# A four-layer graph network on one core: the terms of a split message written in their own order, the message read across

### What is the reference?

```python
h = jnp.maximum(_layernorm(x, axis=-1), 0.0)
x = x + _L0_gnn_ref(h, edge_index, L0_gnn_W1, L0_gnn_b1, L0_gnn_W2, L0_gnn_b2)
h = jnp.maximum(_layernorm(x, axis=-1), 0.0)
x = x + _L1_gnn_ref(h, src, dst, edge_weight)
...
# in _L0_gnn_ref
msg_s = coef[:, None] * jnp.einsum('eij,ej->ei', L_sd, xd)
msg_d = coef[:, None] * jnp.einsum('eji,ej->ei', L_sd, xs)
out = x - jnp.zeros_like(x).at[src].add(msg_s) - jnp.zeros_like(x).at[dst].add(msg_d)
...
# in _L1_gnn_ref
xi = x[edge_src]
xj = x[edge_dst]
msg = edge_vals[:, None] * xi * xj / (D + E_ * xi + H * xj)
f = f + jax.ops.segment_sum(msg, edge_src, num_segments=n)
```

### What does the change do?

In the writing of each 16-bit term the output access pattern and the input access pattern exchange roles. Before, the message was read in its own order (tile by channel) and each term was written through a transposed view, consecutive two-byte elements 32 bytes apart. After, the term is written in its own order (channel by tile, contiguous) and the message is read through a transposed view, consecutive f32 elements 128 bytes apart. The remainder between terms in layer 1 (`mt`) is now kept channel by tile too, so that it is read as it was written. The values, the number of operations and their order in the program stay.

```diff
@@ parts0 (ScalarE, layer 0) @@
                 for d in ends_of:
-                    last = nc.scalar.activation(part_h[:, 0, d].rearrange("p c t -> p t c"), m[:, :, d, :], ACT.Copy)
+                    last = nc.scalar.activation(part_h[:, 0, d], m[:, :, d, :].rearrange("p t c -> p c t"), ACT.Copy)
@@ split3 (VectorE, layer 1) @@
-                parts = [part_b[:, q].rearrange("p c t -> p t c") for q in range(3)]
-                c.link(v.tensor_copy(parts[0], msg), lambda: meanwhile(5))
-                c.link(v.tensor_tensor(mt[:, :, 0, :], msg, parts[0], ALU.subtract), lambda: meanwhile(6))
-                c.link(v.tensor_copy(parts[1], mt[:, :, 0, :]), lambda: meanwhile(7))
-                c.link(v.tensor_tensor(parts[2], mt[:, :, 0, :], parts[1], ALU.subtract), lambda: meanwhile(8))
+
+                parts = [part_b[:, q] for q in range(3)]
+                across = msg.rearrange("p t c -> p c t")
+                rest = mt[:, :, 0, :].rearrange("p c t -> p c t")
+                c.link(v.tensor_copy(parts[0], across), lambda: meanwhile(5))
+                c.link(v.tensor_tensor(rest, across, parts[0], ALU.subtract), lambda: meanwhile(6))
+                c.link(v.tensor_copy(parts[1], rest), lambda: meanwhile(7))
+                c.link(v.tensor_tensor(parts[2], rest, parts[1], ALU.subtract), lambda: meanwhile(8))
@@ split_message (VectorE, layer 0) @@
-                    v.tensor_tensor(part_h[:, 1, 0].rearrange("p c t -> p t c"), m[:, :, 0, :],
-                                    part_h[:, 0, 0].rearrange("p c t -> p t c"), ALU.subtract).then_inc(s_split0, 1)
+                    v.tensor_tensor(part_h[:, 1, 0], m[:, :, 0, :].rearrange("p t c -> p c t"), part_h[:, 0, 0],
+                                    ALU.subtract).then_inc(s_split0, 1)
```

### What did one profiled run look like?

How to read it: one execution, slowest core, us unless ns; L and a number is a source line. 1 busy time by engine, 2 the same in 40 slices (tenths; PEclk the granted TensorE clock), 3 DMA queues, 4 the chain that set the end, 5 groups by cost and what they waited for, 6 DMA issues and landing times. The chain is left out here.

```text
span 3475.4 us, 55173 instructions
## 1 busy us (share of the span) xinstructions
PE 2711.2 (78%) x15942; PEld 2139.3 (62%) x15942; DVE 2780.3 (80%) x5714; ACT 1203.6 (35%) x2268; POOL 2278.2 (66%) x2358
## 2 busy tenths in 40 slices
PE   5519979798898912999999996788847888879892
PEld 5507767677776712888888885444416666656661
DVE  8747988888797827999999996888834888888883
ACT  0004646465464501666656663000001212212120
POOL 0267767767676356777777773655533777777774
PEclk8557999899897956999999998999956999999996
DMA  3031111111111013122111111333301222212211
GB/s 114 9 108 17 18 30 18 32 17 23 23 16 32 6 29 109 23 26 26 24 24 26 26 22 45 110 106 107 110 18 29 38 53 36 53 41 47 49 36 24
DMA packets 154214, 147.75 MB, mean 43 GB/s; under 512 B 62463, under 2 KB 136197, under 8 KB 150972
## 3 DMA queue, kind: packets, MB, share of 16 engines
q1 hardware_dynamic: 85628, 123.39, 12.3%
q0 software_dynamic: 68544, 23.89, 6.8%
HBM read 117.10 MB, written 30.02 MB: 42 GB/s over the span
## 5 line engine op out<-in xcount | busy, mean ns | idle before, releaser
L658 POOL DMA_INDIRECT gat<-table,istage x1800 | 1867.0, 1037 | 618.2 <-issue 489.6
L1919 PE MATMUL p_ends<-onehot,stat_m 128*112 128x448 bf16 x4000 | 973.4, 398 | 43.7 <-DVEq L1719 33.0
L1919 PEld LDWEIGHTS p_ends<-onehot,stat_m 128*112 128x112 bf16 (+1 forms) x4000 | 889.5, 305 | 108.8 <-issue 83.1
L1119 DVE TENSOR_SCALAR onehot<-iota_lo,lstage 128x448 bf16<-128x448 f16 x1000 | 357.4, 370 | 94.2 <-PE p_ends L1919 92.9
L658 POOL DMA_INDIRECT gat<-table2f,istage x200 | 208.5, 1042 | 150.1 <-ACT wide L964 94.9
L853 ACT ACTIVATE hid<-p_pair,b1c 128x512 f32<-128x512 f32 x200 | 126.5, 684 | 490.7 <-PE p_pair L2249 490.7
L2115 PE MATMUL p_pair<-stat_m,tabs 112*112 112x512 f16 x800 | 196.8, 390 | 62.8 <-DVE stat_m L1470 62.8
L1999 PEld LDWEIGHTS p_pair<-w,hid 128*128 128x128 f32 x1600 | 209.1, 204 | 51.6 <-issue 51.4
L788 ACT ACTIVATE ea<-iota_lo,lstage 128x448 f16<-128x448 f16 x200 | 122.1, 658 | 332.0 <-PE p_ends L1919 266.2
L1470 DVE TENSOR_SCALAR stat_m<-onehot,row_lo 112x1536 f16<-112x1536 f16 (+1 forms) x400 | 187.1, 519 | 43.9 <-DVE wide L1827 25.7
L2271 PE MATMUL p_pair<-w2t,hid 128*128 128x256 f32 x800 | 212.2, 411 | 7.9 <-DVEq L1816 7.6
(11 more groups left out here) (330 smaller groups left out, 5378.9 us busy)
## 6 DMA issues: line engine op xcount, KB each, us to landing
onehot<-digits_t SPq DMA_DIRECT2D x100, 336.0 KB, 3.9
gat<-table,istage POOLq DMA_INDIRECT x1800, 2.4
running<-wide SPq DMA_DIRECT2D x15, 1280.0 KB, 5.4
stat_m<-starts SPq DMA_DIRECT2D x10, 1600.0 KB, 6.4
onehot<-digits_t SPq DMA_DIRECT2D x50, 224.0 KB
stat_m<-digits_t SPq DMA_DIRECT2D x50, 178.5 KB
starts<-wide SPq DMA_DIRECT2D x1, 8000.0 KB, 23.5
packed<-digits_t SPq DMA_DIRECT2D x25, 280.0 KB, 4.3
```

The lines of the kernel that those rows point to most:

```text
L658: pool.indirect_dma_start(row(s, t, d), None, table, bass.IndirectOffsetOnAxis(istage[:, s, d, t:t + 1], 0)).then_inc(landed[s], 16)
L1119: row = v.tensor_scalar(onehot_row(4, g, 0, k), iota_lo[0:EP, :], lstage[:, s, 0, t:t + 1], None, ALU.is_equal)
L1919: last = te.matmul(acc, masks[:, s, q, :, g * og + k], onehot_row(ring, g, d, k), start=False, stop=False, skip_group_check=True)
```

### How fast was the old version?

| | |
|---|---|
| time, median of 3 runs | 3476.42 us (3475.86 to 3488.2) |
| the profiled execution's own time | 3477.18 us |
| its span | 3475.4 us |
| busy: TensorE, VectorE, ScalarE, GpSimd | 2711.2, 2780.3, 1203.6, 2278.2 us |
| granted TensorE clock, mean | 0.871 |

### Did it help?

Change in run time: -0.93%.

Run beside each other, the kernel before took 3487.83 us and the changed kernel 3444.45 us (medians of 7 runs each); the ratio by all runs is 0.9907, 95% interval 0.9884 to 0.993. By the ratio about 32 us were won where 75 were forecast (the two medians lie 43 us apart, the two profiled executions 32.7). The profiled execution of the changed kernel took 3444.45 us, its span is 3442.7 us.

A forecast was written before the change was run, and what follows sets the result against it. VectorE was taken to bound layer 1, with TensorE next, and TensorE to be ahead in layer 0. Layer 1's 50 us and layer 0's 25 us sum to 75 us, giving 3400 us, range 3345 to 3450.

The forecast's parts named there:

- forecast gain of 75 us: Whole kernel: 50 us from layer 1 and 25 us from layer 0, giving 3400 us.
- the forecast 1.0: Layer 1: 1.0 us a chunk won, 50 us, out of VectorE's 1.5 us a chunk less work.
- so it takes over as the bound: Layer 1: TensorE, idle 1.27 us a chunk, becomes the bound before all of VectorE's 1.5 us saving shows.
- the mechanism: Layer 0: ScalarE's shorter term copy frees the packed copy TensorE waits for, 0.5 us a chunk, 25 us.
- The feared cost: Both layers: f32 reads at 128 bytes' stride cost more than the scattered writes did, about 3520 us.
- The strongest way to a slower time: Reads across dearer than scattered writes: layers 1 and 0 lose 0.6 and 0.3 us a chunk; slower given 0.05.
- about 210 had been allowed: Reading the f32 message across was priced like the scattered read, about 210 ns more per operation.

### Why was the prediction wrong in size?

**The main cause.** Of the forecast gain of 75 us, 50 were to come from layer 1 and 25 from layer 0; layer 1 lost 6.1 us and layer 0 won 40.7. The forecast gave layer 1 its 50 us, because VectorE, its busiest engine, would lose 1.5 us of work a chunk and TensorE would become the bound after 1.0 us of that. VectorE did lose 1.66 us a chunk (3.34 to 1.68 us for the four operations), and layer 1 gained nothing (743.5 us before, 749.6 after). The bound that took over was neither of the two: it was GpSimd, which makes 11 gathers for each chunk. With layer 1's split alone changed the ratio to the kernel before was 1.0003 (0.998 to 1.0027). With two of the 11 gathers left out the split brought 55.7 us in layer 1 (746.8 to 691.1 us), and leaving them out without the split brought nothing (ratio 0.9997). So the saving was real, and it went into a wait for gathered rows.

That the 55.7 us, 1.14 us a chunk, come so near the forecast 1.0 is partly luck. These are 600 us of layer 1 with nine gathers, first without the split's change, then with it (from and to, length, then the busy time and instructions of TensorE, its weight load, VectorE, ScalarE and GpSimd, the granted TensorE clock, DMA share, GB/s):

```profile
1400.00:2000.00 600.00, 549.89 (x2944) 493.02 (x2945) 559.75 (x1102) 379.62 (x671) 409.28 (x393) 0.95 0.18 24
1400.00:2000.00 600.00, 570.85 (x3188) 518.24 (x3186) 555.53 (x1193) 405.63 (x718) 445.93 (x424) 0.98 0.19 25
```

At 15.2 and 14.1 us a chunk, TensorE's idle time fell from 1.27 to 0.69 us a chunk, 0.6 us of the gain. The other half is TensorE's own busy time, 14.0 us a chunk before and 13.4 after, at a granted clock of 0.95 and 0.98; no term of the forecast stood for it.

**The step that failed** is "so it takes over as the bound", said of TensorE. Only VectorE and TensorE were set against each other; GpSimd, at 545.4 busy of 700 us, looked like an engine with 22% to spare. The rows of the kernel before held the answer. These are GpSimd's waits in layer 1, from 1400 to 2100 us (total us, times, longest):

```profile
POOL gat L658 <- issue: 139.0, 477, 0.3
POOL gat L658 <- DVEq L1263: 7.3, 24, 0.3
```

Nearly all of GpSimd's idle time is 0.3 us in front of each gather, put down to no wait at all. We read it as part of the gather, since it stands there in every kernel that was profiled, also where nine gathers leave GpSimd waiting for VectorE (90.4 us before 315 gathers, 0.3 each). Counted in, GpSimd was at work for 545.4 + 139.0 = 684.4 of 700 us, and the time it waited for anyone was at most 7.3 us, 0.16 us a chunk. With gathers of that length, 0.16 us a chunk was all that VectorE's saving could win there for long, not 1.0. The changed kernel shows the takeover happen: GpSimd enters layer 1 ahead of VectorE, and the first five chunks came after 13.7, 15.2, 13.7, 14.4 and 13.8 us, the pace that the forecast had in mind; then the lead was used up and the pace was 15.1 to 15.9 us, with a wait of VectorE for the gathered rows in nearly every chunk.

**Why layer 1 even lost 6 us.** The loss goes with the split: layer 1 took 744.2 and 744.0 us in the two kernels with one line of layer 0 changed, and 753.8 with layer 1's split alone. GpSimd's groups in layer 1, 1400 to 2050 us, first the kernel before, then the changed one (count, busy us, mean ns, idle before):

```profile
L658 POOL DMA_INDIRECT gat<-table,istage x471 | 501.8, 1065 | 137.4 <-issue 130.7 <-DVEq L1263 6.7
L648 POOL COPY istage<-ends 128x32 int32 x43 | 11.4, 265 | 0.1
```

```profile
L658 POOL DMA_INDIRECT gat<-table,istage x463 | 480.1, 1037 | 136.0 <-issue 121.3 <-DMA gat<-table,istage 8.2 <-POOL istage L648 6.3
L648 POOL COPY istage<-ends 128x32 int32 x42 | 34.7, 826 | 0.1
```

Its gathers became a little shorter (11 x 28 ns, 0.3 us a chunk), but its copy of the indices, once a chunk, went from 265 to 826 ns: 0.25 us more a chunk in all. Over the 44 steps behind the first five that makes 11 us, where 11.9 were lost; the first five had won 5.8. The copy now starts while VectorE is in the middle of a 16-bit product. From the timeline of the changed kernel (start us, length us):

```profile
1700.88 1.08 DVE L1137 TENSOR_TENSOR stat_m<-part_b,hmask_s 128x1792 bf16<-128x1792 bf16 x1
1701.49 0.75 POOL L648 COPY istage<-ends 128x32 int32 x1
```

The product ends at 1701.96 and the copy at 1702.24, 0.28 us behind it, a little more than the shortest copy takes (207 ns). So it is with all 42 copies of the stretch: 37 started inside such a product and 5 just ahead of one, while another operation of VectorE ran, and each ended 0.06 or 0.28 us behind the product. In the kernel before none of 43 started there. The Trainium skill (SBUF — State Buffer, "SBUF: two separate sides") says that VectorE and GpSimd share a pair of ports under a lock that one holds for a whole instruction, also where VectorE reads two SBUF inputs and GpSimd's operation reads SBUF; this overlap agrees. Not every operation of VectorE holds the copy up. In the kernel before with nine gathers all 39 copies started inside one that takes one input from PSUM (`p_pair`), and they ended 0.15 us ahead of it, 0.22 us long:

```profile
1702.29 1.29 DVE L1481 SCALAR_TENSOR_TENSOR prod<-stat_m,row_high,p_pair 112x1024 f16<-112x1024 f16 x1
1703.20 0.23 POOL L648 COPY istage<-ends 128x32 int32 x1
```

That the longer copy is what made layer 1 6 us longer is read from these rows only; no run took it away.

**Layer 0: the mechanism was right, and its size too small.** The forecast said that ScalarE's term copy stands ahead of the packed copy that TensorE waits for, 0.5 us a chunk, 25 us, and that VectorE's shorter subtraction would only lengthen VectorE's wait. With ScalarE's line alone changed the kernel took 0.988 of the time before (0.9837 to 0.9924) and the steady chunk went from 17.3 to 16.7 us; with VectorE's alone the ratio was 1.0006 (0.9981 to 1.0031) and its wait for TensorE grew by 0.6 us a chunk. Of layer 0's 40.7 us, 24.8 are won in its 44 ordinary steps from chunk to chunk, 0.56 us each, as forecast. A further 13.1 us lie in the four chunks at block ends (150.5 to 137.4 us together) and 2.8 us in the first step. At a block end TensorE idles for some 13 us, and behind it its granted clock is 0.50, which is 1.2 GHz. These are stretches of 7 us behind the fourth block end, first before, then after (from and to, length, TensorE's busy us, its granted clock, DMA share, GB/s):

```profile
1069.00:1076.00 7.00, 6.84 (x20) 0.50 0.11 9
1076.00:1083.00 7.00, 7.00 (x22) 0.50 0.19 33
1083.00:1090.00 7.00, 7.00 (x26) 0.50 0.00 0
1090.00:1097.00 7.00, 7.00 (x26) 0.50 0.00 0
```

```profile
1040.50:1047.50 7.00, 6.89 (x20) 0.50 0.09 9
1047.50:1054.50 7.00, 7.00 (x41) 0.94 0.19 35
1054.50:1061.50 7.00, 6.53 (x41) 1.00 0.00 0
```

In the kernel before the low clock lasted 28 us or a little more, in the changed one about 7. In the four profiled kernels with the old ScalarE line 8 of 16 such chunks took 39 us or more, in the three with the new one 1 of 12. The runs show that difference, not what brings it about; that the new line causes it stays open. No step of the forecast stood for these 13 us, so it is luck that the total came as near to 75 us as it did.

**The feared cost was not there.** The strongest way to a slower time was a read across, at 128 bytes' stride, that costs more than the scattered two-byte write did; it was put near 3520 us. The copy that reads across takes 375 ns against 283 for the contiguous one, the subtraction 605 against 413: 92 and 192 ns more, where about 210 had been allowed. The scattered write had cost 709 against 283, 426 ns more. The Trainium skill (SBUF — State Buffer, the note on cachelines under "Door 1") has each step to a new 16-byte line pay; the read across does pay here, and far less than the scattered write.

### What carries over to other kernels?

Before you hand a saving to the next-busiest engine, count for every engine how long it waits for others: an engine at 78% busy whose gaps are all put down to no wait, 0.3 us at each instruction, is as full as one at 93%. Turn the transposition of a 16-bit copy to the reading side where the read is f32: it halved the two copies here that read across (709 to 375 ns on VectorE, 1319 to 673 on ScalarE). But its worth is set by the engine that bounds the stage, and a change in one line of a lightly loaded engine (ScalarE at 55%) can be worth more than one on the busiest, when that line stands ahead of what the bound waits for.

### What did the runs show of the hardware?

A gather of 128 rows on GpSimd took 0.94 us at the shortest, with 0.30 us between two, 1.25 us from start to start. By an estimate from these figures 11 of them and the copy (0.27 us) need about 14.0 us of a chunk. The rest up to 15.2 us is gathers that took longer: their mean in the kernel before was 1.07 us, and single ones in the changed kernel reached 1.9 us. With nine gathers a chunk instead of eleven their mean in the kernel before was 1132 ns instead of 1065. What lengthens a gather was not separated.
